# A three-layer relational graph network on one core: counts per chunk, names ahead at summed tiles, and two dense blocks per item early in a layer

### What does this kernel compute?

```python
# x: (6250, 256) f32; 200000 edges sorted by dst; dst = 6250 * u**2 (u uniform), src uniform; 8 kinds
def _rgcn_layer(x, W, root, bias, src, dst, seg):          # seg = edge_type * N_NODES + dst
    agg = jax.ops.segment_sum(x[src], seg, num_segments=N_REL * N_NODES)
    agg = agg.reshape(N_REL, N_NODES, -1)
    return jnp.einsum('rnd,rde->ne', agg, W) + x @ root + bias
h = x
for l in range(2):
    h = relu(_rgcn_layer(h, weights[l], roots[l], biases[l], src, dst, seg))
h = sigmoid(_rgcn_layer(h, weights[2], roots[2], biases[2], src, dst, seg))
out = layernorm(x + h)                                      # over the 256 features
```

### Which lines change?

Count units are walked chunk by chunk instead of by aligned pairs of chunks (at least two chunks each); the first visit opens the PSUM sum itself, and the opening and closing matmuls of all sums are 2 columns wide or gone. VectorE makes a unit's first mask ahead of the quads before it. In layers two and three the first two groups take their 7 blocks in four items, as 2, 2, 2 and 1; so the summed tiles are items 8 and 23 instead of 14 and 29. Behind a summed tile, ScalarE names four quads before its other work, and the next group's first block is loaded at that tile. An odd group is copied out at the tile item. Blocks are loaded and multiplied between parts of an item's quads. The windows' minimum lengths grow to match.

```diff
+SHARES = ((2, 2, 2, 1), (2, 2, 2, 1)) + 2 * (7 * (1,),)
+AHEAD = 4
+SPARE = 2
 def runs(l):
     for g in range(GROUPS):
-        made.append(("dense", g, s, s + BLOCKS))
-        s += BLOCKS
+        b = 0
+        for many, items in itertools.groupby(SHARES[g]):
+            n = len(list(items))
+            made.append(("dense", (g, b, many), s, s + n))
+            b += n * many
+            s += n
...
+def after_tile(l, s):
+    return l > 0 and isinstance(s, int) and s > 0 and TILE[l][s - 1] < KT
...
 # ScalarE
-def name_rows(l, t, after_one):
+def name_rows(l, t, after_one, ahead=1, after=(None,)):
-    quad(new)
-    new = act.snap(new + 2)
+    for _ in range(ahead):
+        quad(new)
+        new = act.snap(new + 2)
     after_one()
-    with act.Fori(new, end, 2) as g:
-        quad(g)
+    for i, load in enumerate(after):
+        with act.Fori(cut(act, new, end, i, len(after)), cut(act, new, end, i + 1, len(after)), 2) as g:
+            quad(g)
+        if load:
+            load()
 def item(l, s, t, kind, g, s0):
+    late = after_tile(l, s)
+    blocks, after = (), (None,)
+    if kind == "dense":
+        blocks = blocks_at(g, s, s0)
+        after = [lambda: load_block(l, g[0], blocks[0], 1), None]
+        if len(blocks) == 2:
+            after = [after[0], lambda: load_block(l, g[0], blocks[1], 0), None,
+                     lambda: load_block(l, g[0], blocks[1], 1)]
     def after_one():
+        if late and l == L - 1:
+            last_steps(s - 1, TILE[l][s - 1])
...
-        if kind == "dense":
-            load_block(l, g, s, s0, 0)
+        if kind == "dense" and not late:
+            load_block(l, g[0], blocks[0], 0)
+        if kind == "tile" and l and 2 * g + 2 < GROUPS:
+            load_block(l, 2 * g + 2, 0, 0)
...
-        name_rows(l, t, after_one)
-    if kind == "dense":
-        load_block(l, g, s, s0, 1)
-    if l == L - 1:
+        name_rows(l, t, after_one, AHEAD if late else 1, after)
+    if l == L - 1 and kind != "tile":
         last_steps(s, t)
 # VectorE: windows' least lengths (in quads past the first)
-V.tensor_scalar(v["some"][:, :], part_no[:, :], float(KT + MANY), 2.0, ALU.is_lt, ALU.mult)
-V.tensor_scalar(v["least"][:, :], v["some"][:, :], 2.0, None, ALU.add)
+V.tensor_scalar(v["some"][:, :], part_no[:, :], float(KT + MANY), None, ALU.is_lt)
+link(V.tensor_scalar(v["least"][:, :], v["some"][:, :], 3.0, None, ALU.add))
+link(V.tensor_scalar(v["some"][:, :], part_no[:, :], float(KT + TWICE), 5.0, ALU.is_lt, ALU.mult))
+link(V.tensor_tensor(v["least"][:, :], v["least"][:, :], v["some"][:, :], ALU.max))
+for t in AFTER:
+    link(V.tensor_scalar(v["some"][:, :], part_no[:, :], float(t), float(AHEAD + 2), ALU.is_equal, ALU.mult))
+    link(V.tensor_tensor(v["least"][:, :], v["least"][:, :], v["some"][:, :], ALU.max))
...
+def chunk_hots(u, turn, c):
+    slot = dve.snap(turn & (HOTS - 1))
+    dve.wait_ge(hot_free, turn + 1)
+    V.tensor_scalar(flat(low_hot[:, ds(slot, 1), :]), iota_16[:, 0:P], low_t[:, column(c, 1)], None, ALU.is_equal)
+    V.tensor_scalar(flat(key_hot[:, ds(slot, 1), :]), iota_16[:, :], unit_key[:, ds(u, 1)],
+                    key_t[:, column(c, 1)], ALU.add, ALU.is_equal).then_inc(hots_ready, 1)
...
 # TensorE
+def open_sum():
+    mm(acc[:, D:D + SPARE], lhsT=nought[0:1, 0:P], rhs=nought[0:1, 0:SPARE], start=True, stop=False)
+def close_sum():
+    return mm(acc[:, 0:SPARE], lhsT=nought[0:1, 0:P], rhs=nought[0:1, 0:SPARE], start=False, stop=True)
...
+    def visit(turn, start):
+        slot = pe.snap(turn & (HOTS - 1))
+        pe.wait_ge(hots_ready, turn + 1)
+        for d in range(PAIR):
+            made = mm(ps_count[d][:, 0:COUNT], lhsT=flat(low_hot[:, ds(slot, 1), :]),
+                      rhs=flat(key_hot[:, ds(slot, 1), d * COUNT:(d + 1) * COUNT]), start=start, stop=False)
+        made.then_inc(hot_free, 1)
     pe.wait_ge(count_taken, u + 1)
-    for d in range(PAIR):
-        mm(ps_count[d][:, 0:COUNT], lhsT=nought[0:1, 0:P], rhs=nought[0:1, 0:COUNT], start=True, stop=False)
-    with pe.Fori(0, many) as i:
-        pair(i)
+    visit(past, True)
+    with pe.Fori(1, many) as i:
+        visit(pe.snap(past + i), False)
     for d in range(PAIR):
-        made = mm(ps_count[d][:, 0:COUNT], lhsT=nought[0:1, 0:P], rhs=nought[0:1, 0:COUNT],
+        made = mm(ps_count[d][:, 0:SPARE], lhsT=nought[0:1, 0:P], rhs=nought[0:1, 0:SPARE],
                   start=False, stop=True)
...
     if kind == "dense":
-        dense_part(l, g, s, s0, 0)
+        dense_part(l, g[0], blocks[0], 0)
+        dense = [None, lambda: dense_part(l, g[0], blocks[0], 1)]
+        if len(blocks) == 2:
+            dense += [lambda: dense_part(l, g[0], blocks[1], 0), lambda: dense_part(l, g[0], blocks[1], 1)]
...
+    elif kind == "dense":
+        add_steps(*steps_here, dense)
...
-    if kind == "dense":
-        dense_part(l, g, s, s0, 1)
```

More of the change, by code:

```diff
@@ L28 @@
 from concourse import mybir
+import itertools
 from contextlib import ExitStack
@@ L58 @@
 NEAR = 4
+SHARES = ((2, 2, 2, 1), (2, 2, 2, 1)) + 2 * (7 * (1,),)
 BPLAN = 2
-PACK = 10
+PACK = 11
+AHEAD = 4
 XNODES = 16
+SPARE = 2
 XWINDOWS = KT * P // XNODES
@@ L96, in relational_graph_layers @@
     FIRST_X = T - sum(XPARTS)
+    TWICE = sum(len(share) for share in SHARES if 2 in share)
     def runs(l):
@@ L128, in relational_graph_layers @@
     TILE = [tiles(l) for l in range(L)]
+    def after_tile(l, s):
+        return l > 0 and isinstance(s, int) and s > 0 and TILE[l][s - 1] < KT
+    AFTER = sorted({TILE[l][s] for l in range(1, L) for s in range(T) if after_tile(l, s)})
     def looped(l, s0, s1):
@@ L245, in relational_graph_layers @@
         xv, xi = plan_columns("x_")
-        uv, ui = (columns("u_", ("last_1", "from_end", "far", "first", "last", "lo", "hi", "many")),
-                  columns("u_", ("i0", "i1", "i2", "i3"), I32))
+        uv = columns("u_", ("last_1", "from_end", "far", "first", "last", "many"))
         past = sb("past", [P, 1])
@@ L293, in relational_graph_layers @@
         hot_free = sem("hot_free")
-        pair_ready = sem("pair_ready")
+        hots_ready = sem("hots_ready")
         count_ready = sem("count_ready")
@@ L389, in tile_of, with block_of, blocks_at, closes @@
             return TILE[l][s - lag] if isinstance(s, int) else t - lag
-        def block_of(l, g, s, s0):
-            return (l - 1) * GROUPS * BLOCKS + g * BLOCKS + (s - s0)
+        def block_of(l, g, b):
+            return (l - 1) * GROUPS * BLOCKS + g * BLOCKS + b
+        def blocks_at(of, s, s0):
+            g, first, many = of
+            return [first + many * (s - s0) + i for i in range(many)]
+        def closes(kind, of, s0, s1):
+            return kind == "dense" and of[1] + of[2] * (s1 - s0) == BLOCKS
         def stages_before(s):
@@ L409, in walk @@
                 if done:
-                    done(l, kind, g)
+                    done(l, kind, g, s0, s1)
         @block.sync
@@ L598, in load_root, with load_block @@
                 act.dma_start(flat(rin[:, ds(at, 1), :]), rtab[l % 2][ds(t * P, P), :]).then_inc(r_in, 16)
-            def load_block(l, g, s, s0, part):
-                n = block_of(l, g, s, s0)
+            def load_block(l, g, b, part):
+                n = block_of(l, g, b)
                 if not isinstance(n, int) or n > 0:
@@ L839, in _ @@
             ends(near, near_lo, uv, uv["far"][:, :])
[L840 to L847, removed]
+            link(V.tensor_tensor(uv["many"][:, :], uv["last"][:, :], uv["first"][:, :], ALU.subtract))
+            link(V.tensor_scalar(counts[:, 4:5], uv["many"][:, :], 1.0, 1.0, ALU.max, ALU.add))
             dve.wait_ge(sum_ready, 1)
@@ L858, in _ @@
             dve.wait_ge(sum_ready, 2)
-            V.scalar_tensor_tensor(bplan_c[:, 0:1], uv["lo"][:, :], float(1 << PACK), counts[:, 4:5], ALU.mult, ALU.add)
+            V.scalar_tensor_tensor(bplan_c[:, 0:1], uv["first"][:, :], float(1 << PACK), counts[:, 4:5], ALU.mult, ALU.add)
             V.tensor_tensor(bplan_c[:, 1:2], acc[:, 6:7], counts[:, 4:5], ALU.subtract)
@@ L917, in one_hots @@
                     builders[0][0]()
+                    builders[0][1]()
                 after_first()
                 for i in range(parts):
-                    if builders and i:
-                        builders[i][0]()
+                    if builders:
+                        if i:
+                            builders[i][1]()
+                        if i + 1 < parts:
+                            builders[i + 1][0]()
                     with dve.Fori(cut(dve, second, end, i, parts), cut(dve, second, end, i + 1, parts), 2) as g:
@@ L924, in one_hots @@
                     if builders:
-                        builders[i][1]()
+                        builders[i][2]()
             def layer_sum(l, s, to):
@@ L973, in count_units, with first_hots, other_hots @@
                     past = dve.snap(past + many)
-                def hots(k):
```

(62 more changed lines are left out.)

13 lines of the change are left out of this document (6 added, 7 removed).

### What does the profiler show before the change?

The page is one execution under the profiler, slowest core; times in us unless marked ns, Lnnn a source line. Parts: engine busy times, 40 slices in busy tenths (PEclk is TensorE's granted clock), DMA queues, the critical chain, the costliest instruction groups (busy, mean ns, idle before and its releaser), DMA issues.

```text
span 5850.5 us, 96950 instructions
## 1 busy us (share of the span) xinstructions
PE 4986.4 (85%) x16394; PEld 2957.2 (51%) x16395; DVE 2248.1 (38%) x5169; ACT 506.8 (9%) x1506; POOL 3911.8 (67%) x4072
## 2 busy tenths in 40 slices
PE   7999888888899999867899999988767778988665
PEld 4555544444455555444555555555444444555444
DVE  5121355555565565522333333344322222233333
ACT  2222100000000000000000000000000011111111
POOL 1554577766567776477777566577677776776776
PEclk9999989999899999988999999999988898999877
DMA  5554444444455555445666677555555565666443
GB/s 184 175 174 163 132 133 142 161 157 151 142 179 180 175 187 169 163 145 161 180 191 206 183 216 207 173 163 173 150 145 153 162 189 162 203 204 180 117 122 106
DMA packets 619556, 974.13 MB, mean 167 GB/s; under 512 B 198081, under 2 KB 443469, under 8 KB 619469
## 3 DMA queue, kind: packets, MB, share of 16 engines
q0 software_dynamic: 195072, 532.94, 31.5%
q10 hardware_dynamic: 410612, 428.87, 22.0%
q1 hardware_dynamic: 13785, 11.32, 0.6%
HBM read 728.76 MB, written 244.03 MB: 166 GB/s over the span
## 4 chain that ended last, share of the span: by engine, by line
PE 48%; POOL 22%; issue 15%; DMA 5%; DVE 4%; DVEq 3%; ACTq 2%; ACT 1%; POOLq 0%; SPq 0%
POOL gath L484 22%; PE bank L1183 21%; PE bank L1123 13%; PE bank L1282 8%; DMA gath<-ytab,rowslot 4%; PE bank L1251 3%; PE bank L1116 2%; DVE key_hot L986 1%; PE bank L1263 1%; DMA gath<-in_x,rowslot 1%; DVEq L984 1%; DVEq L343 1%; DVEq L374 1%; DVE low_hot L984 0%; PE bank L1102 0%
## 5 line engine op out<-in xcount | busy, mean ns | idle before, releaser
L484 POOL DMA_INDIRECT gath<-ytab,rowslot x3744 | 3603.1, 962 | 1547.7 <-issue 1095.5
L1183 PE MATMUL bank<-gath,hot 128*128 x9328 | 2573.5, 425 | 596.8 <-SPq L462 504.9
L1183 PEld LDWEIGHTS bank<-gath,hot 128*128 128x128 f32 x9328 | 1854.7, 209 | 1288.2 <-issue 1024.2
L875 DVE SCALAR_TENSOR_TENSOR hot<-node_no,base,dst_t 128x256 f32<-128x256 f32 x2142 | 1022.2, 486 | 1798.5 <-PE bank L1183 1754.9
L1123 PE MATMUL bank<-w_sb,h_t 128*128 128x512 f32 x2352 | 1037.0, 594 | 0.0
L1282 PE MATMUL bank<-dense 128*128 128x512 f32 x1568 | 705.0, 604 | 37.8 <-DMA dense<-htab 37.8
L1123 PEld LDWEIGHTS bank<-w_sb,h_t 128*128 128x128 f32 x2352 | 448.7, 191 | 502.4 <-issue 490.9
L484 POOL DMA_INDIRECT gath<-in_x,rowslot x320 | 305.8, 956 | 368.1 <-ACT rowslot L553 280.6
L572 ACT COPY rowslot<-rows_t x936 | 181.1, 193 | 4278.5 <-PE bank L1183 3764.9
L1282 PEld LDWEIGHTS bank<-dense 128*128 128x128 f32 x1568 | 297.5, 193 | 400.1 <-issue 355.2
L1251 PE MATMUL bank<-key_hot,low_hot 128*128 x1136 | 283.0, 342 | 141.6 <-DVE key_hot L986 124.2
(11 more groups left out here) (206 smaller groups left out, 1040.8 us busy)
## 6 DMA issues: line engine op xcount, KB each, us to landing
ytab<-ystage ACTq DMA_DIRECT2D x294, 512.0 KB
gath<-ytab,rowslot POOLq DMA_INDIRECT x3744, 2.8
dense<-atab ACTq DMA_DIRECT2D x56, 1024.0 KB
atab<-dense ACTq DMA_DIRECT2D x64, 784.0 KB
dense<-atab ACTq DMA_DIRECT2D x56, 768.0 KB
dense<-htab ACTq DMA_DIRECT2D x56, 512.0 KB
dense<-htab ACTq DMA_DIRECT2D x56, 384.0 KB
rtab<-rstage ACTq DMA_DIRECT2D x147, 128.0 KB
```

The source lines that it names most:

```text
L484: pool.indirect_dma_start(out=gath[:, i, :], out_offset=None, in_=table, in_offset=bass.IndirectOffsetOnAxis(ap=rowslot[:, i:i + 1], axis= ...
L875: V.scalar_tensor_tensor(hot[:, 2 * j:2 * j + 2, :], node_no[:, :].unsqueeze(1).broadcast_to([P, 2, P]), base[:, ds(row, 1)], given[:, col ...
L1183: made = mm(acc[:, 0:D], lhsT=hot[:, i, :], rhs=gath_flat[:, ds(of[i], D)], start=False, stop=False)
```

### How long did it take before?

| what | value |
|---|---|
| median of three runs | 5857.45 us |
| profiled execution, its own time | 5852.6 us |
| its span | 5850.5 us |
| TensorE busy (PE) | 4986.4 us, 85% |
| GpSimd busy (POOL) | 3911.8 us, 67% |
| VectorE busy (DVE) | 2248.1 us, 38% |
| ScalarE busy (ACT) | 506.8 us, 9% |
| chain that ended last | PE 48%, POOL 22%, issue 15%, DMA 5%, DVE 4% |

### What did the forecast say?

GpSimd and TensorE take turns at setting the time, with 1248 gathers bounding each layer from below at about 1570 us. The terms gave 5857 - 120 - 40 - 75 + 10 = 5632 us, range 5560 to 5720.

### Faster or slower?

Change in run time: -4.1%.

The changed kernel takes 5611.36 us (median of four runs, 5606.81 to 5615.45) beside 5852.59 us for the kernel before on the same chip: a ratio of 0.9587, 95% interval 0.957 to 0.9603. The profiled span went from 5850.5 to 5604.7 us.

What follows compares the result with a forecast made beforehand.

Steps and rivals of the forecast that it cites:

- Layer one: In layer one 62+45+50+30 = 187 us of TensorE work and waits leave; 120 counted, as GpSimd partly becomes the limit.
- the narrower opening and closing matmuls: In layer one, 392-wide opening matmuls (62.0 us) go and closing ones (66.9 us) shrink, perhaps to a third.
- the dropped visits: In layer one's counting, 128 units need about 3.5 visits each instead of 4.1 to 4.4: 50 us of matmuls.
- 30 us of waits: In layer one, part of the 129.3 us that TensorE waits for VectorE's masks leaves: 30 us.
- Double blocks early: In layer two, six dense blocks move from TensorE-bound late items to earlier ones with slack: 40 us net gain.
- The stops at summed tiles: In layers two and three, sixteen gathers named ahead cover 20 us at each of four GpSimd stops: 75 us back.
- Longer minimum windows: Longer minimum windows repeat some quads: 10 us added.
- The way to slower: ScalarE's dense-buffer waits starve GpSimd in doubled items and repeated quads lengthen gather-bound layers: 5880 us; slower had chance 0.03.

### Why was the prediction right, and where its steps were not?

The forecast was 5632 us in a range of 5560 to 5720, and the kernel takes 5611 us. The direction and the mechanism held: GpSimd starves for row names where TensorE is slow to free the slots. So did the total of layer one, but by luck in part, for its terms were mis-sized both ways and then cut by a third. The split of layer one's gain, the source of the gain at the summed tiles and one small term did not hold.

**The main cause.** Over half of the gain, 127 of 241 us, is layer one, and it comes mainly from the dropped chunk visits (a unit is two nodes whose edges are counted, and a visit the two matmuls that count one chunk for it). With the units rounded out to chunk pairs again and all else of the change kept (568 visits instead of 442) the kernel took 5750.7 us instead of 5611.4, and the stretch of layer one's gathers grew from 1619.7 to 1767.8 us. GpSimd's waits for names in layer one, behind its first few gathers, are 168.2 us in the kernel before, 29.2 us in the changed one, and 194.6 us with the pairs put back.

**Layer one: 120 us forecast, 127 us measured, with the parts mis-sized.** The number of visits came as forecast (about 3.5 for each of the 128 units; 442 in all). The prediction gave the narrower opening and closing matmuls 107 us of TensorE's time and the dropped visits 50 us of matmuls and 30 us of waits, and took two thirds of the sum. Measured alone, the wide opening and closing matmuls cost 5 us in the total, within the noise, and 15 us in layer one; the visits cost 139 and 148 us. The failed step was to price both by TensorE's busy time. One more 392-column matmul in each visit, 442 in all at 0.34 us a record, left the time at 5611.0 us. What layer one follows is the time that TensorE spends at the units with its waits: 561.6 us before and 420.4 us after the change, 554.2 us with the pairs put back, 434.8 us with the wide matmuls, 428.6 us with a third matmul in each visit. A visit's two matmuls take 0.50 us, but inside a unit TensorE starts its third and later visits 0.93 us after one another, and a third matmul leaves that at 0.90 us. 126 such visits, at the 0.96 us that they take in the kernel with the pairs, are 121 us. One more mask of VectorE in each visit, which starts 0.16 us ahead of the next, made layer one 33 us longer. How much of the distance is VectorE's masks and how much the two engines' loops was not settled.

A second part lies outside the visits. TensorE's mean granted clock over layer one's stretch, as a share of full speed, is 0.946 in the kernel before, 0.954 in the changed one and 0.922 with the pairs put back, and the matmuls that sum gathered rows take 766, 746 and 793 us there. The prediction had no such term, and no run shows how much of the time goes through the clock or what lowered it.

The parts put back alone (148, 15 and, for the late mask, 31 us) add up to more than the 127 us. One reason is that the loop over single chunks is itself dearer than that over pairs: from a unit's first visit to its last TensorE takes 326 us in the kernel before and 365 us in the new loop with the same 568 visits.

**The first mask made ahead was left out of the sum,** but for a part of the 30 us of waits. Made late again, it costs 17 us, and 31 us in layer one.

**Double blocks early: 40 us forecast, 32 us measured.** The prediction moved six dense blocks of counts from layer two's late items to earlier ones with slack. With one block in each of 28 items again (and the minimum behind a summed tile one quad shorter, which keeps the number of gathers) the kernel took 5643.0 us, 32 us more. Layer two's stretch grew by 40.5 us, and layer three's did not, where GpSimd is the limit with either order. That run also puts the summed tiles back where they were. The step held: the early items had room for the added blocks (GpSimd made 155 gathers in 195 us with TensorE at 177.91 us), and the late ones lost a block that had kept TensorE at 193 of 195 us.

**The stops at summed tiles: 75 us forecast for names ahead.** GpSimd stopped four times where a tile is summed by kind, for 88.8 us in the kernel before, and the four stops did vanish. But with only one quad named ahead instead of four the kernel is 25 us slower, and the stops that come back are 50.6 us. So the step valued the names ahead at three times what taking them out costs. It reckoned with sixteen gathers named ahead, 20 us for each stop; but the kernel before already named one quad ahead, so the change added twelve, 15 us. The stops that came back are 12.6 us on average. The rest of the stops went with the other changes at these tiles; which of them did it stays open. In layer two a stop also stands in for shorter waits behind it, so its length is not its price: two stops of 32 us there made the layer 17 us longer.

**Longer minimum windows, which were to repeat some quads: 10 us forecast, nothing measured.** Both kernels make 3744 gathers. The step failed in its form as much as in its size: gathers are rounded up to rings of 32 in each layer, so extra quads cost nothing or a whole ring. With one block per item and the same minimum of seven quads a layer had 1280 gathers and the kernel took 5785.5 us; with a minimum of six it had 1248 and took 5643.0 us.

**The way to slower that the prediction named,** ScalarE held up by dense buffers in the doubled items, did not show: in the doubled items of layer two only one wait for names is over 1 us (2.5 us), and those of over 6 us all lie behind gather 780 of 1248, in the late items. In layer three none is over 1 us.

### What carries over to other kernels?

Price the removal of work by the time that the engine spends at it, waits and turns of the loop included, and not by its busy time: here 126 dropped visits were worth 148 us of layer one for 0.50 us of matmuls each, and a matmul added inside every visit cost 8 us there and nothing that the total shows. Look also at what the change does to the clock of the matmuls beside it. When one engine takes over as the limit, ask of each part of a change by itself what the others leave to gain; only runs that undo one part tell. Where a plan rounds work up to whole rings, look at how far the count is from the next ring before changing any minimum.

### What did the runs show of the hardware?

- Two VectorE instructions in a row overlap: a 784-column mask starts 0.16 us after a 128-column one that takes 0.24 us, so summed busy times overstate what they cost. This agrees with the Trainium skill, VectorE: DVE Perf Modes, The DRAIN you can't avoid, by which an instruction that is not held starts before the pipe is empty of the one in front.
- A two-column matmul of noughts takes 163 to 172 ns in the records, a 392-column one 327 to 349 ns.
- The same matmuls of gathered rows took 410 ns each (mean) over layer one's stretch at a mean granted clock of 0.954, and 433 ns at 0.922.
- GpSimd's gathers kept their pace in layers two and three where no name was missing: some 0.95 us each and 0.30 us between them, 155 in 195 us, beside a TensorE busy for 128 or for 178 us of 195 and DMA traffic of 120 or 205 GB/s.
